# Expert weights held in SBUF as two fp16 terms, read through a register, in the feed-forward stage of an attention and mixture-of-experts layer

## The diff under test

The 2 MB of fp32 expert weights are loaded once, with one DMA issued near the end of attention. ScalarE makes a high fp16 part of 64 times each expert's weights, VectorE the fp16 rest; the biases are split likewise on GpSimd. In the expert stage TensorE loads, for each group, four offsets from SBUF into registers and addresses the weights by them. One `up` is now, for each of its four column blocks, four fp16 matmuls (bias by a one-hot column, high by high, high by low, low by high) in place of one fp32 matmul. The rows are split into two fp16 terms too (`evac_slots` on ScalarE, `low_slots` on VectorE). VectorE's bias addition goes away; Gelu reads PSUM. The indirect DMAs of the weights go away. The order of work on GpSimd, ScalarE and VectorE within a group is changed.

```diff
-        wbuf = zaf[:, 0:WR * FI].rearrange("p (u f) -> p u f", u=WR)
-        o = WR * FI
-        xst = zaf[:, o:o + 2 * GT].rearrange("p (u n) -> p u n", u=2)
+        w1s = zaf[:, 0:NE * FI].rearrange("p (e f) -> p e f", e=NE)
+        xs = zaf[:, 0:XR * G4 * RW].rearrange("p (u k n) -> p u k n", u=XR, k=G4)
+        o = max(NE * FI, XR * G4 * RW)
+        xst = zaf[:, o:o + 2 * GT].bitcast(F16).rearrange("p (u s n) -> p u s n", u=2, s=2)
         o += 2 * GT
         assert o <= NC_ * CH
         o = NC_ * CH
-        xs = zaf[:, o:o + XR * G4 * RW].rearrange("p (u k n) -> p u k n", u=XR, k=G4)
-        o += XR * G4 * RW
+        w1h = zaf[:, o:o + NE * FI // 2].bitcast(F16)
+        o += NE * FI // 2
+        w1l = zaf[:, o:o + NE * FI // 2].bitcast(F16)
...
+            sp.wait_ge(t_ps, (NB - 1) * HALVES)
+            sp.dma_start(w1s, w1.rearrange("e p f -> p e f")).then_inc(w1_in, 16)
             sp.wait_ge(put_ok, 16 * NT)
-            sp.wait_ge(t_ps, NB * HALVES)
+            sp.wait_ge(w16_ok, NE)
...
+            def bias_halves():
+
+                nc.gpsimd.memset(b16, 0.0).then_inc(b16_step, 1)
+                pool.wait_ge(b16_step, 1)
+                nc.gpsimd.tensor_scalar(b16[0:NE, :], b1s[0:NE, :], WS, 0.0, ALU.mult, ALU.add).then_inc(b16_ok, 1)
+                pool.wait_ge(b16_ok, 1)
+                on = slice(LO, LO + NE)
+                nc.gpsimd.tensor_scalar(b1s[on, :], b1s[on, :], WS, 0.0, ALU.mult, ALU.add).then_inc(b16_step, 1)
+                pool.wait_ge(b16_step, 2)
+                nc.gpsimd.tensor_scalar(b16[on, :], b1s[on, :], 1.0, 0.0, ALU.mult, ALU.add).then_inc(b16_step, 1)
+                pool.wait_ge(b16_step, 3)
+                nc.gpsimd.tensor_tensor(b16[on, :], b1s[on, :], b16[on, :], ALU.subtract).then_inc(b16_ok, 1)
+                pool.wait_ge(b16_ok, 2)
...
-            def weights(j):
-
-                at = bass.IndirectOffsetOnAxis(ap=widx[:, j:j + 1], axis=0)
-                nc.gpsimd.indirect_dma_start(out=wbuf[:, j % WR, :], out_offset=None, in_=w1r,
-                                             in_offset=at).then_inc(w_in[j % WR], 16)
...
+            bias_halves()
...
-            pool.wait_ge(own_ok, 2)
-            for j in range(WR):
-                weights(j)
             for g in range(TG + 1):
-                for half in range(2):
-                    for j in range((g + 2) * G4 + 2 * half, (g + 2) * G4 + 2 * half + 2):
-                        if j < SL:
-                            pool.wait_ge(up_ps, j - WR + 1)
-                            weights(j)
-                    if g > 0 and half == 0:
-                        invert(grs[:, (g - 1) * G4:g * G4], sv1_ok, g, sr1_ok)
+                if g >= 2:
+                    invert(grs[:, (g - 2) * G4:(g - 1) * G4], sv2_ok, g - 1, sr2_ok)
+                if g > 0:
+                    invert(grs[:, (g - 1) * G4:g * G4], sv1_ok, g, sr1_ok)
                 if g >= 2:
                     send(g - 2)
-                if g > 0:
-                    invert(grs[:, (g - 1) * G4:g * G4], sv2_ok, g, sr2_ok)
+            invert(grs[:, (TG - 1) * G4:TG * G4], sv2_ok, TG, sr2_ok)
             send(TG - 1)
...
-            pe.wait_ge(own_ok, 1)
-            for f in range(FC):
-                last = nc.tensor.matmul(score[0][:, f * SL:(f + 1) * SL], b1s[:, f * P:(f + 1) * P], oh8,
-                                        start=True, stop=True)
-            last.then_inc(bt_ps, 1)
...
+            def experts(g):
+
+                _, at = nc.values_load_multi_w_load_instructions(
+                    woff[0:1, g * G4:(g + 1) * G4], engines=[mybir.EngineType.PE], min_val=0, max_val=(NE - 1) * FI,
+                    skip_runtime_bounds_check_because="the owner of a tile is clamped to the last expert")
+                return at
+
+            def up(j, at):
 
                 g, k = divmod(j, G4)
-                pe.wait_ge(xt_ok, g + 1)
-                pe.wait_ge(w_in[j % WR], 16 * (j // WR + 1))
-                reuse(pe, pre_ok, j - G4 + 1)
+                pe.wait_ge(xl_ok, g + 1)
+                reuse(pe, gel_ok, j - G4 + 1)
                 for f in range(FC):
-                    last = nc.tensor.matmul(pre_bank[j % G4][:, f * P:(f + 1) * P], wbuf[:, j % WR, f * P:(f + 1) * P],
-                                            xst[:, g % 2, k * P:(k + 1) * P], start=True, stop=True)
+                    pre = pre_bank[j % G4][:, f * P:(f + 1) * P]
+                    nc.tensor.matmul(pre, b16[:, f * P:(f + 1) * P],
+                                     oh16[:, j:j + 1].broadcast_to([LO + NE, P]), start=True, stop=False)
+                    w = ds(at[k] + f * P, P)
+                    for half, part in ((w1h, 0), (w1h, 1), (w1l, 0)):
+                        last = nc.tensor.matmul(pre, half[:, w], xst[:, g % 2, part, k * P:(k + 1) * P],
+                                                start=False, stop=(half is w1l))
                 last.then_inc(up_ps, 1)
...
-            pe.wait_ge(bt_ok, 1)
+            pe.wait_ge(own_ok, 2)
+            pe.wait_ge(b16_ok, 2)
+            pe.wait_ge(w16_ok, NE)
+            pe.wait_ge(ao_ok, NG)
+            at = experts(0)
             turn_slots(0)
-            up(0)
-            up(1)
+            up(0, at)
+            up(1, at)
             for j in range(SL):
                 if j % G4 == 1 and j // G4 + 1 < TG:
                     turn_slots(j // G4 + 1)
                 if j + 2 < SL:
-                    up(j + 2)
+                    if (j + 2) % G4 == 0:
+                        at = experts((j + 2) // G4)
+                    up(j + 2, at)
                 down(j)
...
+            def high_part(e):
+
+                nc.scalar.activation(w1h[:, e * FI:(e + 1) * FI], w1s[:, e, :], ACT.Copy, scale=WS).then_inc(w16_step, 1)
+
             def evac_slots(g):
 
                 act.wait_ge(xt_ps, g + 1)
                 reuse(act, up_ps, (g - 1) * G4)
-                nc.scalar.activation(xst[:, g % 2, :], tra[g % 2][:, :], ACT.Copy).then_inc(xt_ok, 1)
+                nc.scalar.activation(xst[:, g % 2, 0, :], tra[g % 2][:, :], ACT.Copy).then_inc(xt_ok, 1)
 
             def gelu(j):
 
-                act.wait_ge(pre_ok, j + 1)
-                v = gel[:, j % GR, :, :]
-                nc.scalar.activation(v, v, ACT.Gelu).then_inc(gel_ok, 1)
+                act.wait_ge(up_ps, j + 1)
+                reuse(act, dn_ps, j - GR + 1)
+                nc.scalar.activation(gel[:, j % GR, :, :].rearrange("p k n -> p (k n)"), pre_bank[j % G4], ACT.Gelu,
+                                     scale=1.0 / WS).then_inc(gel_ok, 1)
...
+            act.wait_ge(w1_in, 16)
+            act.wait_ge(t_ps, NB * HALVES)
+            for e in range(NE):
+                high_part(e)
...
-                    gelu(g * G4 + 1)
                     if g + 1 < TG:
                         evac_slots(g + 1)
-                    gelu(g * G4 + 2)
+                    gelu(g * G4 + 1)
                 if prev:
                     norm_y(g - 1, st1_ok, nm1_ok)
                 if work:
+                    gelu(g * G4 + 2)
                     gelu(g * G4 + 3)
...
-            V.tensor_scalar(oh8, owner[0:NE, :], lane[0:NE, :], None, ALU.is_equal).then_inc(own_ok, 1)
-            V.tensor_scalar(widx, owner, float(P), lane, ALU.mult, ALU.add).then_inc(own_ok, 1)
-            dve.wait_ge(bt_ps, 1)
-            V.tensor_copy(b1t, score[0][:, 0:FC * SL].rearrange("p (k j) -> p k j", k=FC)).then_inc(bt_ok, 1)
-            dve.wait_ge(bt_ok, 1)
+            V.tensor_scalar(oh16, owner[0:LO + NE, :], lane[0:LO + NE, :], None, ALU.is_equal).then_inc(own_ok, 1)
+            V.tensor_scalar(woff, owner, float(FI), None, ALU.mult).then_inc(own_ok, 1)
+            for e in range(NE):
+                dve.wait_ge(w16_step, e + 1)
+                V.scalar_tensor_tensor(w1l[:, e * FI:(e + 1) * FI], w1s[:, e, :], WS, w1h[:, e * FI:(e + 1) * FI],
+                                       ALU.mult, ALU.subtract).then_inc(w16_ok, 1)
...
-            def bias(j):
-
-                dve.wait_ge(up_ps, j + 1)
-                if j >= GR:
-                    dve.wait_ge(dn_ps, j - GR + 1)
-                V.tensor_tensor(gel[:, j % GR, :, :], pre_bank[j % G4].rearrange("p (k n) -> p k n", k=FC),
-                                b1t[:, :, j:j + 1].broadcast_to([P, FC, P]), ALU.add).then_inc(pre_ok, 1)
+            def low_slots(g):
+
+                dve.wait_ge(xt_ok, g + 1)
+                V.tensor_tensor(xst[:, g % 2, 1, :], tra[g % 2][:, :], xst[:, g % 2, 0, :],
+                                ALU.subtract).then_inc(xl_ok, 1)
...
+            low_slots(0)
             for g in range(TG + 1):
-                work, prev = g < TG, 0 < g
-                if work:
-                    bias(g * G4)
+                if g > 0:
+                    leave(g - 1)
+                    variance(g - 1, FFN_EPS, sv1_ok)
                 if g >= 2:
                     shift(g - 2, sr2_ok, st2_ok)
```

(104 more changed lines are left out.)

## The computation

```python
router_logits = x @ Wr.T
expert_idx = jnp.argmax(jax.nn.softmax(router_logits, axis=-1), axis=-1)
inter = jnp.zeros((x.shape[0], W1.shape[2]), dtype=x.dtype)
for e in range(E):
    mask = (expert_idx == e)[:, None].astype(x.dtype)
    inter = inter + mask * jax.nn.gelu(x @ W1[e] + b1[e], approximate=False)
y = inter @ Wo + bo + x
mu = jnp.mean(y, axis=-1, keepdims=True)
var = jnp.mean(jnp.square(y - mu), axis=-1, keepdims=True)
out = (y - mu) * jax.lax.rsqrt(var + LN_EPS) * gamma + beta
```

## Baseline

| | before |
|---|---|
| median of 3 runs | 1026.7 us |
| the profiled execution's own time | 1021.7 us |
| its span | 1019.8 us |
| PE, DVE, ACT, POOL busy | 656.6, 781.3, 592.7, 562.6 us |
| mean granted clock of TensorE | 0.803 |

### One profiled run, no edit

The page is one execution under the profiler, slowest core; times in us unless marked ns, Lnnn a source line. Parts: engine busy times, 40 slices in busy tenths (PEclk is TensorE's granted clock), DMA queues, the critical chain, the costliest instruction groups (busy, mean ns, idle before and its releaser), DMA issues.

```text
span 1019.8 us, 18367 instructions
## 1 busy us (share of the span) xinstructions
PE 656.6 (64%) x5466; PEld 521.1 (51%) x5466; DVE 781.3 (77%) x2356; ACT 592.7 (58%) x868; POOL 562.6 (55%) x969
## 2 busy tenths in 40 slices
PE   2640367887777867958868859788972502956850
PEld 1320045665655645736646647567862501956740
DVE  5798899999799799889979979999647600656561
ACT  3541968678677767766777866876434100534441
POOL 2250465855836747648546655635136077577753
PEclk9785558989987969979879778789995555979895
DMA  8131021121111111111211211112100025444310
GB/s 264 47 63 20 0 42 22 23 42 22 23 36 26 22 21 34 28 21 21 41 22 21 41 22 21 21 22 83 27 1 0 0 106 195 150 133 133 115 36 12
DMA packets 88053, 50.48 MB, mean 49 GB/s; under 512 B 69403, under 2 KB 82078, under 8 KB 87984
## 3 DMA queue, kind: packets, MB, share of 16 engines
q1 hardware_dynamic: 81968, 32.82, 14.3%
q0 software_dynamic: 6016, 16.92, 5.0%
HBM read 21.12 MB, written 12.35 MB: 33 GB/s over the span
## 4 chain that ended last, share of the span: by engine, by line
DVE 40%; PE 22%; issue 15%; POOL 11%; ACT 9%; DVEq 1%; DMA 1%; ACTq 0%; POOLq 0%; SPq 0%
DVE za L1435 12%; PE yps L816 9%; DVE za L1442 7%; DVE zb L1413 5%; PE tra L794 4%; DVE za L1449 3%; POOL out_x L651 3%; ACT za L1153 3%; POOL rows_d L637 3%; PE tra L790 2%; POOL zb L657 2%; PE score L717 1%; PE score L737 1%; POOL var L657 1%; ACT pt L1126 1%
## 5 line engine op out<-in xcount | busy, mean ns | idle before, releaser
L1435 DVE SCALAR_TENSOR_TENSOR za<-za,acb 128x256 f32<-128x256 f32 (+1 forms) x512 | 212.1, 479 | 2.9 <-ACT za L1119 2.9
L816 PE MATMUL yps<-pt,vone 128*72 128x128 f32 x1536 | 199.4, 286 | 0.0
L737 PE MATMUL score<-opd 32*128 32x128 f16 (+1 forms) x1024 | 87.7, 275 | 166.3 <-DVE mxs L1442 97.3
L816 PEld LDWEIGHTS yps<-pt,vone 128*72 128x72 f32 x1536 | 181.6, 151 | 6.6 <-issue 3.8
L1442 DVE CUSTOM_DVE_ANT_0 za<-score,za 128x256 f32<-128x256 f32 (+1 forms) x512 | 150.4, 354 | 21.4 <-DVE za L1435 19.5
L556 POOL CAST mterm<-mxs 128x4 bf16<-128x4 f32 (+1 forms) x96 | 48.2, 502 | 193.5 <-DVE mxs L1442 180.0
L737 PEld LDWEIGHTS score<-opd 32*128 32x128 f16 x1024 | 32.1, 98 | 221.6 <-DVE mxs L1442 110.1
L1413 DVE TENSOR_SCALAR zb<-score 128x1024 f32<-128x1024 f32 x96 | 113.1, 1218 | 29.3 <-issue 25.6
L794 PE MATMUL tra<-ident,za 128*128 128x128 f32 x768 | 134.0, 303 | 0.0
L1153 ACT ACTIVATE za<-zb 128x1024 f32<-128x1024 f32 x96 | 100.4, 1046 | 35.0 <-DVE zb L1413 34.8
L1126 ACT ACTIVATE pt<-tra 128x512 f32<-128x512 f32 x192 | 106.6, 595 | 15.0 <-PE tra L794 12.6
(11 more groups left out here) (213 smaller groups left out, 1205.2 us busy)
## 6 DMA issues: line engine op xcount, KB each, us to landing
rows_d<-za SPq DMA_DIRECT2D x1, 5280.0 KB, 21.3
za<-rows_d SPq DMA_DIRECT2D x10, 528.0 KB, 3.8
za<-in_w,zb POOLq DMA_INDIRECT x40, 3.8
out_x<-zb,za POOLq DMA_INDIRECT x40, 2.3
xin<-in_x SPq DMA_DIRECT2D x1, 512.0 KB, 5.0
opd<-stk SPq DMA_TRANSPOSE x32, 4.3
rows_d<-big,zb POOLq DMA_INDIRECT x32, 2.4
big<-in_wo SPq DMA_DIRECT2D x1, 256.0 KB
```

The lines of the kernel that those rows point to most:

```text
L737: last = nc.tensor.matmul(bank2[:, col:col + width], opd[32 * r:32 * r + 32, par, kind, 0, tt, g, :], opd[32 * r:32 * r + 32, par, kind, 1 ...
L816: last = nc.tensor.matmul(yps[0:YW, col:col + P], vflat[:, par, t, first:first + YW], pt[:, k % 4, n * P:(n + 1) * P], start=(k == 0 and n ...
L1435: last = V.scalar_tensor_tensor(v, v, acb[:, par, tt * H + h:tt * H + h + 1], v, ALU.mult, ALU.mult)
```

## On the chip

New time over old: 1.0097, so slower.

The changed kernel takes 1034.86 us, the median of 8 runs (1030.53 to 1040.3), against 1025.68 us (1021.85 to 1027.18, 8 runs) for the kernel before. The ratio is 1.0097, with a 95% interval of 1.0068 to 1.0126: about 9 us slower, where 10 us faster was forecast. The profiled execution took 1031.18 us, its span is 1029.4 us, the mean granted clock 0.805.

A forecast was written before the change was run, and what follows sets the result against it. GpSimd was taken to bound the expert stage. Gains of 11.4 us over six groups and 2 us at the start, less 1 us for preparation and 2 us for `up`, gave 10.4 us, for 1016 us; range 1003 to 1030 us.

The forecast's parts named there:

- GpSimd sets the pace: Expert stage: GpSimd's fetches, stores and powers, 5.9 + 5.5 + 2.1 = 13.5 us a group, bound the old kernel.
- The forecast of 11.5 us a group: Expert stage: without fetches a group falls to 11.5 us, 1.9 us less; six groups give 11.4 us.
- The gain forecast for taking the fetches away: Expert stage: 11.4 us from six groups and perhaps 2 us at the start, before costs.
- the start: Start of the expert stage: eight fetches stood ahead of the first power; removing them gives perhaps 2 us.
- GpSimd full: Expert stage: 13.5 us of GpSimd work a group against 13.4 us between stores, so GpSimd has no idle time.
- the price of `up`: TensorE in the expert stage: four fp16 matmuls taken as equal to one fp32 matmul, two instructions of 303 ns.
- register arithmetic and weight loads: TensorE's `up`: an allowance of 2 us for register arithmetic and added weight loads.
- the strongest way to the other side: TensorE: `up` goes from about 1.2 to 3 us, some 17 us a group, ending near 1060 us; slower had chance 0.16.
- That loop stays; it gains a VectorE step: Expert stage: the loop from store through row load, `up`, `down`, norms and power to next store rules at 11.5 us.
- The preparation of the weights: Before and under the 32 indirect writes: load, conversions and biases fit where engines idle; 1 us allowed.
- the forecast's sum: Whole kernel: the gains less the allowances come to 10.4 us, for 1016 us.

## Afterwards

### Why the prediction was wrong

The main cause of the slower time is in how the new work was put on TensorE and VectorE, and it has two parts that were each shown by undoing them. First, the bias became a matmul over 40 rows in front of three matmuls over 128 rows, once in every column block of 128. A block takes 0.433 us so (rows 0 to 7 hold the high parts of the bias, rows 32 to 39 the low parts), and 0.225 us when the bias matmul is filled with zeros to 128 rows; with that edit alone the kernel took 1021.5 us instead of 1034.9 us. Second, VectorE made the low fp16 part of the next group's rows ahead of the last addition of the group to be stored. With that order turned round alone the kernel took 1027.5 us, and with both edits 1005.1 us, 2% less than the 1025.6 us of the kernel before.

Point by point:

- That GpSimd sets the pace of the old kernel's groups, and that its fetches hold them up, was right. With the fetches left out and nothing else changed, the old kernel took 1010.9 us instead of 1025.2 us, 14.3 us less, at 12.0 us a group. The forecast of 11.5 us a group was 0.5 us too short. The gain forecast for taking the fetches away, 13.4 us with the start of the stage and before any cost, was nearly the measured one, but in part by luck: between the two profiles the nine groups give 8.3 us, not 11.4 us, the start 1.5 us, not 2 us, and another 2.6 us come at the very end, where nothing was forecast.
- The forecast called GpSimd full, since fetches, stores and powers add up to 13.5 us a group. That sum counts idle time as cost. GpSimd is busy for 58.2 of the 80 us (24.4 + 21.2 + 12.6), and for 10.3 us it waits for the other engines (5.7 us before the powers and 1.6 us before the stores for VectorE, 3.0 us before the fetches for TensorE). Idle and busy time of one engine always add up to the time that passes, so the agreement with 13.4 us proves little; the run without the fetches shows it.
- The step that failed most was the price of `up`: four fp16 matmuls were taken as equal to one fp32 matmul of two instructions, with 2 us over the whole stage for register arithmetic and weight loads. One `up` is 1.73 us at full clock (four blocks of 0.433 us) against 0.89 us before (eight fp32 instructions, from one start to the next operation's). The busy sums (55.4 us for `up` in 80 us, against 30.0 us before) point the same way but do not measure it: with the bias matmul at 128 rows, where a block takes half the time, they are still 51.0 us. The danger was named, as the strongest way to the other side (an `up` of 3 us through register addressing and weight loads), but for the wrong reason and with a wrong size: with constant addresses, the registers still loaded, the kernel took 1035.5 us and the block stayed at 0.43 us.
- The number of matmuls was not the trouble. At 128 rows each matmul of 128 columns follows the last after 0.056 us, and an `up` of 16 of them takes 0.89 us, the same as the fp32 one. That four fp16 matmuls equal one fp32 matmul would have held if all matmuls had had the same rows; it asked for the columns and the count, and did not look at the 40 rows of the bias operand that stand in the diff.
- The forecast said of the chain from store over row load, `up`, `down` and norms to the next store "That loop stays; it gains a VectorE step". That was right in the words and wrong in the sum. The diff put the low part, which needs the next group's rows, ahead of the last addition, which needs only finished data, in the program of one engine. The rows wait for a store, and the next store waits for the addition: this makes a loop of one group, 13.6 us long (landing 2.2, row load 3.6, transposes 0.7, high part 0.6, low part 0.7, last addition 0.6, four stores with their gaps 5.2). In the forecast a loop over the buffers was carried over from the old kernel at 11.5 us a group. So even without the dearer `up` the period stays where it was: with the bias matmul at 128 rows and the order left, the chain still runs through the same links, 13.9 us a group over the first six, with TensorE idle. With the order turned round as well a group took 11.8 us, near the 11.5 us that the forecast had put in.
- The preparation of the weights was to cost 1 us. The second of the 32 indirect writes takes 4.88 instead of 0.96 us. It starts 0.84 us behind the start of VectorE's eight low parts of the weights and ends 0.83 us behind their end; it lengthens the only work that the stage waits for there by 3.9 us. The Trainium skill's page "GPSIMD Engine Reference", Specifications, lists GpSimd's SBUF interfaces as shared with VectorE, with contention when a VectorE instruction has two SBUF inputs. The low part is such an instruction, and the trace agrees with contention (4.88 against 0.96 us). No run moved the conversion, so this share is read from the traces alone.

How the 9.6 us between the spans of the two profiles (1019.8 and 1029.4 us) add up: 3.9 us in that write, 8.1 us from the stage's first transposes to the last store of the first group, where TensorE's longer tiles are not hidden by anything, 2.8 us ahead of the expert stage, which varies by this much between profiles, less 1.9 us over the nine later groups and 3.3 us at the very end, which stay unexplained.

The 8.1 us are not the longer `up` at full clock alone. After the first transposes the clock stayed at 0.50 for 13.1 us, against 6.0 us in the kernel before. The three `up` that start in that time take 2.62 us each instead of 1.73 us, so an estimate from these rows is 2.7 us for them. The long stretch goes with the 40-row bias: it is 12.7 to 22.0 us in the four profiles that have it, and 5.5 to 7.1 us in the other four. That the pauses between the matmuls hold the clock down is not shown. Neither the forecast's sum nor its strongest rival had a term for it.

What the row count does inside TensorE is not shown. The Trainium skill's page "TensorEngine Tiling (Array Packing)", Key Properties, says that a change of tiling mode, though not of tile, drains the engine. That would fit, if going between 40 and 128 rows is such a change, which no run shows: the pause comes on the way from 40 rows to 128 and on the way back, and goes with the difference in rows. The runs show the pause and what removes it, not the drain.

### What to carry to other kernels

A small extra matmul, a bias or a one-hot row, can cost more than its columns say, as the 40-row one did here: try it with the same rows as its neighbours, filled with zeros, and read the distance from start to start, not only busy sums. When work moves to an engine that runs in program order, ask of each new step what it waits for and what stands behind it; a step that waits for a buffer to come free must not stand ahead of the step that frees the next one. And where two limits are nearly equal, undo both at once in one run, since each alone shows less than its share.

### What the runs showed of the hardware

- Going between a 40-row and a 128-row matmul cost about 0.105 us each way at full clock: a column block with two such changes took 0.433 us, without them 0.225 us. At half clock it is about 0.12 us, so it hardly scales with the clock: there (granted clock 0.50) the block starts are 0.655 us apart with the changes (870.11, 870.76, 871.41 us), as these rows of the changed kernel show, and 0.42 us without them (928.11 and 928.53 us), as the last rows show, from the kernel with the 128-row bias and the low part behind the last addition, in a stretch in which its matmuls lie 0.107 us apart.

```profile
870.11 0.28 PE L1035 MATMUL score<-big 40*128 40x128 f16 x1 [1.41 <-DVE za L1630]
...
870.76 0.29 PE L1035 MATMUL score<-big 40*128 40x128 f16 x1
...
871.41 0.29 PE L1035 MATMUL score<-big 40*128 40x128 f16 x1
```

```profile
928.11 0.31 PE L1035 MATMUL score<-big 128*128 128x128 f16 x1
928.21 0.53 PE L1039 MATMUL score<-za 128*128 128x128 f16 x3
928.53 0.31 PE L1035 MATMUL score<-big 128*128 128x128 f16 x1
```

- The mean duration of a matmul in the profile hides this: over the stage it is 234 to 240 ns for the bias matmul with 40 rows and 229 and 238 ns with 128. Only the starts tell the two apart.
- A register in the weight address of a matmul costs nothing measurable: 1035.5 us with constants, 1034.9 us with registers. The registers were loaded in both kernels.
- After 860 us TensorE came from idle at a granted clock of 0.50. The rise to 1.00 came 5.5 to 7.1 us behind the first matmul in the four profiles without a 40-row matmul in the stage, and 12.7 to 22.0 us behind it in the four with one in every block.
- An indirect DMA's issue on GpSimd took 4.88 us instead of 0.96 us beside a series of VectorE instructions with two SBUF inputs, in four profiles; in the two with the 128-row bias the same series lengthened three issues by 1.4 us together.
